# Attention that multiplies probabilities by values projected once per batch

### What does this kernel compute?

```python
h = _layernorm(x) * (1 + ca) + sa
q, k, v = h @ Wq.T, h @ Wk.T, h @ Wv.T
weights = softmax(q @ k.T / sqrt(128))
x = x + ga * (weights @ v)
h = _layernorm(x) * (1 + cb) + sb
probs = softmax(h @ router_w + router_b)      # the two largest of 8 are kept
shared = gelu(h @ sw1 + sb1) @ sw2 + sb2
mixed = sum over e of weight[e] * (gelu(h @ rw1[e] + rb1[e]) @ rw2[e] + rb2[e])
x = x + gb * (shared + mixed)
```

### What does the change do?

The values are projected once per batch from the modulated, transposed input, `ht`, which is now kept for two batches; VectorE copies them out of the bank `a_ps` into the place of the normalised input. The context takes the transposed probabilities as stationary side and the values as moving side, and so comes out by queries, ready for the residual: eight matmuls of 128 columns for one unit instead of four of 256. The out-projection, its copy on ScalarE, the constant row and its addition on GpSimd are gone. Two banks hold the contexts in turn. The residual and the second norm of a unit come one round earlier, and the second norms, the router steps, the weight copy and the transposes of the router's weights have new places in the engines' orders.

```diff
@@ -44,14 +44,15 @@
     WHOLE = 96
-    H2_LATE = ((B - 2, 1), (B - 1, 26))
+    H2_LATE = ((B - 2, 0), (B - 1, 26))
     LOGITS_LATE = ((B - 2, 14), (B - 1, 31))
+    VALUES_AT = {(1, 0): 0, (3, 0): 1, (HB * 2, HT - 1): 2, (U - 2, 0): 3}
+    ROUTE_ATTENTION = (6, 6, 6)
+    ROUTE_PASSAGE = 6
     NORM2_LAST = 20
...
     ROUTE_STEPS = 18
-    ROUTE_ATTENTION = (7, 6)
-    ROUTE_PASSAGE = 6
     ROUTE_AT = (0, 3, 2)
@@ -409,26 +397,15 @@
                 b, first = u // HB, u % HB == 0
-                if first and b:
-                    add_vrow(b - 1)
-                if u == U - 2:
-                    h2_split_lo(0)
-                    norm2(1)
-                if u == U - 1:
-                    add_vrow(B - 1)
                 if not first and b + 2 < B:
                     norm1(b + 2)
-                if u == 1:
-
-                    pool.wait_ge(wvt_ga_ready, 1)
-                    pool.wait_ge(cols1_ready, 1)
-                    pool.tensor_tensor(wvg[:], wvt_ga[:], ca1[:, :, None].to_broadcast([P, B, D]), ALU.mult).then_inc(wvg_ready, 1)
-                if u == U - 3:
-                    norm2(0)
+                if u in (U - 4, U - 2):
+                    norm2((u - U + 4) // HB)
+                if u in (U - 3, U - 1):
+                    h2_split_lo((u - U + 3) // HB)
                 if u >= 3:
...
                         weights_lo(e)
-            h2_split_lo(1)
             for b in range(2, B):
@@ -445,15 +422,16 @@
                     act.wait_ge(cols1_ready, 1)
-                else:
-                    act.wait_ge(ht_lo_ready, b)
-                    act.wait_ge(ht_hi_ready, b)
-                act.activation(ht, a_ps[:], ACT.Identity, scale=ca1[:, b:b + 1], bias=cols[:, SA, b:b + 1]).then_inc(ht_ready, 1)
+                if b >= 2:
+                    act.wait_ge(values_mm, b - 1)
+                    act.wait_ge(ht_lo_ready, b - 1)
+                    act.wait_ge(ht_hi_ready, b - 1)
+                act.activation(ht[:, b % 2], a_ps[:], ACT.Identity, scale=ca1[:, b:b + 1], bias=cols[:, SA, b:b + 1]).then_inc(ht_ready, 1)
                 act.wait_ge(ht_ready, b + 1)
...
                     act.wait_ge(ht_lo_ready, b - 1)
-                act.activation(ht_hi[:, b % 2], ht, ACT.Copy).then_inc(ht_hi_ready, 1)
+                act.activation(ht_hi[:, b % 2], ht[:, b % 2], ACT.Copy).then_inc(ht_hi_ready, 1)
@@ -519,20 +497,18 @@
                         q_split_hi(b + 1)
+                    if i == 0 and u == U - 2:
+                        router_exp(0)
                     if u < U:
                         exps(HT * u + i)
-                    if i == 0 and u == U - 2:
-                        router_exp(0)
-                if u >= 2:
-                    c_evict(u - 2)
-                if u in (U - 3, U - 1):
-                    h2_make((u - U + 3) // HB)
+                    if i == 0 and u in (U - 3, U - 1):
+                        h2_make((u - U + 3) // HB)
+                if u == U:
+                    weight_rows(0)
+                    router_exp(1)
                 if u == 0:
...
                     act.activation(wvt_ga[:], o_ps[:].rearrange("p (b d) -> p b d", b=B), ACT.Copy).then_inc(wvt_ga_ready, 1)
-                if u == 1:
-                    act.wait_ge(vrow_mm, 1)
-                    act.activation(vrow[:], c_ps[:].rearrange("p (b d) -> p b d", b=B), ACT.Copy).then_inc(vrow_ready, 1)
                 if 2 <= u < U:
@@ -636,6 +603,11 @@
                 dve.tensor_tensor(q_lo[:, b % 2, cs], ps, full(q_hi[:, b % 2, cs]), ALU.subtract).then_inc(q_lo_ready, 1)
+
+            def value_evict(b):
+
+                dve.wait_ge(values_mm, b + 1)
+                dve.tensor_copy(v_sb[:, b].rearrange("p t d -> p (t d)"), a_ps[:]).then_inc(values_ready, 1)
@@ -650,10 +622,9 @@
                 dve.wait_ge(rinv_ready, u + 1)
-                dve.wait_ge(attention_ready, u + 1)
-                dve.wait_ge(vrow_added, b + 1)
+                dve.wait_ge(context_ready, u + 1)
                 for t in range(t0, t0 + HT):
-                    i = dve.scalar_tensor_tensor(x1_sb[:, b, t], o_ps[:, (t - t0) * D:(t - t0 + 1) * D], rinv[:, b, t:t + 1],
+                    i = dve.scalar_tensor_tensor(x1_sb[:, b, t], x_ps[u % 2][:, (t - t0) * D:(t - t0 + 1) * D], rinv[:, b, t:t + 1],
                                                  x_sb[:, b, t], ALU.mult, ALU.add)
@@ -818,39 +788,42 @@
                     if u == U - 2:
-                        router_logits(0)
+                        route_on(ROUTE_ATTENTION[0])
                     if u == U - 1:
-                        route_on(ROUTE_ATTENTION[1])
-                    if u >= 3:
-                        row_sums(u - 3)
+                        route_on(ROUTE_ATTENTION[2])
+                    if u >= 2:
+                        row_sums(u - 2)
+                    if (u, 0) in VALUES_AT:
+                        value_evict(VALUES_AT[u, 0])
                     row_max(HT * u + 1)
                 else:
-                    row_sums(u - 3)
+                    row_sums(u - 2)
                 if u:
...
                         ht_split_lo(b + 1)
-                if u >= 3:
-                    residual(u - 3)
-                    stats2(u - 3)
+                    if (u, HT - 1) in VALUES_AT:
+                        value_evict(VALUES_AT[u, HT - 1])
+                if u == U - 2:
+                    route_on(ROUTE_ATTENTION[1])
+                if u >= 2:
+                    residual(u - 2)
+                    stats2(u - 2)
                 if not first and b + 3 < B:
...
                     set_up(u)
-                if u == U - 2:
-                    route_on(ROUTE_ATTENTION[0])
+                if u == U - 3:
+                    router_logits(0)
                 if u == U - 1:
-                    route_on(ROUTE_STEPS - sum(ROUTE_ATTENTION))
-            router_logits(1)
-            route = router_steps(1)
+                    router_logits(1)
+                    route = router_steps(1)
+            weights_t(0)
             route_on(ROUTE_PASSAGE)
...
                 norm2(2, t)
-            row_sums(U - 2)
             row_sums(U - 1)
-            residual(U - 2)
-            stats2(U - 2)
@@ -972,34 +946,36 @@
+            def values(b):
+
+                pe.wait_ge(wvt_ga_ready, 1)
+                pe.wait_ge(ht_ready, min(b + 2, B))
+                if b:
+                    pe.wait_ge(values_ready, b)
+                if b == B - 1:
+                    pe.wait_ge(h2_ready, 1)
+                for k in range(T):
+                    i = pe.matmul(a_ps[:, k * D:(k + 1) * D], ht[:, b % 2, k * P:(k + 1) * P], wvt_ga[:, b], start=True, stop=True)
+                i.then_inc(values_mm, 1)
+
             def context(u):
...
                 b = u // HB
-                pe.wait_ge(n_ready, b + 1)
+                pe.wait_ge(values_ready, b + 1)
                 pe.wait_ge(pt_ready, HT * (u + 1))
-                if u:
-                    pe.wait_ge(ct_ready, u)
-                else:
-                    pe.wait_ge(vrow_ready, 1)
-                for k in range(T):
-                    i = pe.matmul(c_ps[:, 0:HT * P], n_sb[:, b, k], pt_sb[:, u % 2, k], start=(k == 0), stop=(k == T - 1))
+                if u >= 2:
+                    pe.wait_ge(x1_ready, u - 1)
+                for t in range(HT):
+                    for k in range(T):
+                        i = pe.matmul(x_ps[u % 2][:, t * D:(t + 1) * D], pt_sb[:, u % 2, k, t * P:(t + 1) * P], v_sb[:, b, k],
+                                      start=(k == 0), stop=(k == T - 1))
                 i.then_inc(context_ready, 1)
-
-            def project_out(u):
-                b = u // HB
-                pe.wait_ge(ct_ready, u + 1)
-                if u == 0:
-                    pe.wait_ge(wvg_ready, 1)
-                else:
-                    pe.wait_ge(x1_ready, u)
-                for t in range(HT):
-                    i = pe.matmul(o_ps[:, t * D:(t + 1) * D], ct[:, t * P:(t + 1) * P], wvg[:, b], start=True, stop=True)
-                i.then_inc(attention_ready, 1)
...
                 pe.wait_ge(ht_ready, B)
+                pe.wait_ge(values_ready, B - 1 if b == 0 else B)
                 if b:
@@ -1056,27 +1032,23 @@
                         q_project(b + 1)
-                    if i == 0 and u == U - 2:
-                        router(0)
+                    if (u, i) in VALUES_AT:
+                        values(VALUES_AT[u, i])
+                    if i == 0 and u in (U - 3, U - 1):
+                        n2_transposes((u - U + 3) // HB)
                 if u == 0:
...
                     i.then_inc(wv_ga_transposed, 1)
-                if u == 1:
-
-                    pe.wait_ge(wvt_ga_ready, 1)
-                    pe.wait_ge(sa_c_ready, 1)
-                    for n in range(B):
-                        i = pe.matmul(c_ps[:, n * D:(n + 1) * D], sa_c[:, n], wvt_ga[:, n], start=True, stop=True)
```

(72 more changed lines are left out.)

### What did one profiled run look like?

How to read it: one execution, slowest core, us unless ns; L and a number is a source line. 1 busy time by engine, 2 the same in 40 slices (tenths; PEclk the granted TensorE clock), 3 DMA queues, 4 the chain that set the end, 5 groups by cost and what they waited for, 6 DMA issues and landing times.

```text
span 173.1 us, 2942 instructions
## 1 busy us (share of the span) xinstructions
PE 161.0 (93%) x781; PEld 132.1 (76%) x781; DVE 143.2 (83%) x395; ACT 135.5 (78%) x255; POOL 54.5 (32%) x62
## 2 busy tenths in 40 slices
PE   0599999999999987999999999999999999999992
PEld 0588888888889855877878877888888888788860
DVE  2897677765897699999589998989999899989941
ACT  2146998997969939999869679979978899978852
POOL 3246488764999602000087000076000000000000
PEclk9999999999999999999999999999999999999999
DMA  5980000000000292000194010059110068010001
GB/s 188 392 351 2 0 4 0 2 0 4 0 2 0 95 297 98 4 0 2 35 303 157 0 61 0 0 155 297 45 61 0 4 214 271 4 61 1 0 0 61
DMA packets 6751, 13.71 MB, mean 79 GB/s; under 512 B 920, under 2 KB 1328, under 8 KB 6480
## 3 DMA queue, kind: packets, MB, share of 16 engines
q1 hardware_dynamic: 6736, 13.54, 22.6%
HBM read 12.42 MB, written 1.11 MB: 78 GB/s over the span
## 4 chain that ended last, share of the span: by engine, by line
PE 81%; POOL 8%; DVE 6%; DMA 2%; issue 1%; ACT 0%; POOLq 0%; DVEq 0%
PE bank L931 22%; PE bank L933 21%; PE bank L932 21%; PE bank L985 4%; PE bank L972 3%; POOL rstd L363 2%; PE bank L942 2%; POOL w_lo L400 2%; POOL w_lo L401 2%; DMA x_sb<-x 2%; PE bank L1021 1%; PE bank L996 1%; DVE stats L602 1%; DVE x_sb L656 1%; PE bank L1037 1%
## 5 line engine op out<-in xcount | busy, mean ns | idle before, releaser
L549 ACT ACTIVATE p_sb<-bank,late_sb 128x512 f32<-128x512 f32 x72 | 49.1, 684 | 4.9 <-PE bank L933 3.7
L561 ACT ACTIVATE t_hi<-pt_sb 128x512 fp32r<-128x512 f32 x64 | 40.3, 630 | 10.0 <-DVE pt_sb L867 9.2
L875 DVE TENSOR_TENSOR t_lo<-pt_sb,t_hi 128x512 fp32r<-128x512 f32 x64 | 43.8, 685 | 1.9 <-ACT t_hi L561 1.7
L931 PE MATMUL bank<-t_hi,w_hi 128*128 128x512 f32 x72 | 29.4, 409 | 1.5 <-DVE t_lo L875 1.3
L931 PE MATMUL bank<-h_hi,w_hi 128*128 128x512 f32 x72 | 29.1, 404 | 0.0
L933 PE MATMUL bank<-h_hi,w_lo 128*128 128x512 f32 x72 | 28.5, 395 | 0.0
L933 PE MATMUL bank<-t_hi,w_lo 128*128 128x512 f32 x72 | 28.5, 395 | 0.0
L932 PE MATMUL bank<-h_lo,w_hi 128*128 128x512 f32 x72 | 28.4, 395 | 0.0
L932 PE MATMUL bank<-t_lo,w_hi 128*128 128x512 f32 x72 | 28.4, 395 | 0.0
L392 POOL TENSOR_TENSOR ex<-euler,le 128x32 f32<-128x32 f32 x2 | 12.8, 6418 | 40.6 <-DVE le L689 40.6
L867 DVE TENSOR_TENSOR pt_sb<-p_sb,wb_even 128x512 f32<-128x512 f32 x32 | 21.9, 684 | 1.6 <-ACT p_sb L549 1.6
(11 more groups left out here) (129 smaller groups left out, 271.2 us busy)
## 6 DMA issues: line engine op xcount, KB each, us to landing
wb_even<-wt_dram SPq DMA_DIRECT2D x16, 256.0 KB, 5.6
w_sb<-wt_dram SPq DMA_DIRECT2D x16, 256.0 KB, 4.7
w_sb<-w SPq DMA_DIRECT2D x2, 1152.0 KB, 7.9
x_sb<-x SPq DMA_DIRECT2D x4, 256.0 KB, 4.2
out<-x_sb SPq DMA_DIRECT2D x3, 256.0 KB, 2.0
early_sb<-early SPq DMA_DIRECT2D x1, 386.0 KB, 3.3
out<-x_sb SPq DMA_DIRECT2D x2, 128.0 KB, 1.7
late_sb<-late SPq DMA_DIRECT2D x1, 205.5 KB, 3.6
```

Source lines behind the costliest of these rows:

```text
L549: act.activation(act_sb[:, K % SL], hid_ps[K % AHEAD][:], ACT.Gelu, bias=b1[:, k // HC, k % HC:k % HC + 1]).then_inc(gelu_ready, 1)
L561: act.activation(t_hi[:, K % SL], src[:, K % SL], ACT.Copy).then_inc(t_hi_ready, 1)
L875: dve.tensor_tensor(t_lo[:, K % SL], src[:, K % SL], full(t_hi[:, K % SL]), ALU.subtract).then_inc(t_lo_ready, 1)
L931: pe.matmul(ps, lhs[0], rhs[0], start=start, stop=False)
```

### How long did it take before?

| | before |
|---|---|
| median of 3 runs | 174.81 us (174.26 to 174.82) |
| the profiled execution's own time | 175.09 us |
| its span | 173.1 us |
| TensorE matmul busy | 161.0 us (93%) |
| VectorE busy | 143.2 us (83%) |
| ScalarE busy | 135.5 us (78%) |
| GpSimd busy | 54.5 us (32%) |

### What did the forecast say?

The prediction took TensorE to bound the kernel where the change acts; some 0.4 us less work and 0.5 us of idle time won made 0.9 us less, so 173.9 us, range 172.7 to 175.2.

### Faster or slower?

Change in run time: -0.97%.

The kernel took 172.87 us (median of 4 runs, 172.83 to 173.14) against 174.64 us for the kernel before (one more run than in the table ahead, 174.26 to 174.82). The ratio is 0.9903 with an interval of 0.9888 to 0.9918: 1.77 us less. The spans of the two profiled executions are 171.1 and 173.1 us, of executions of 172.89 and 175.09 us; the second is 0.45 us above the median of its kernel.

A forecast was written before the change was run, and what follows sets the result against it.

The forecast's parts named there:

- TensorE's work falls by only some 0.4 us: On TensorE, 4.49 us of out-projections and row product go, value products add about 3.6 us and contexts 0.5 us.
- VectorE sets the pace in the passage, held by GpSimd's rstd: From attention to experts, VectorE waited 1.14 us for rstd before the late normalisation, then TensorE 0.97 us for t_lo.
- 0.5 us of idle time won: In the passage, VectorE about 1 us earlier, less part for a value copy and twelve router steps: 0.5 us won.
- VectorE's lead: In the passage from attention to the experts, VectorE was expected about 1 us earlier than before.
- GpSimd comes in time because it has lost the row additions: GpSimd loses four row additions; this lighter load was one reason for VectorE being about 1 us earlier in the passage.
- off the path: ScalarE's context copies and GpSimd's four row additions go, both claimed to lie off the path; no size given.
- The strongest way to the other side: Last units: VectorE's context waits delay TensorE 0.7 us twice, plus first values; about 175.6 us; chance of over 0.3% slower 0.19.
- The wait for the first values: Part of the case for a slower kernel: one added wait for the first values, with no size of its own.
- The part in the last units: Last attention units: VectorE waits for contexts, work queues behind, and TensorE's scores and weight transposes wait some 0.7 us twice.

### Why was the prediction right in its direction and short in its size?

The forecast was 173.9 us, some 0.9 less than before; the kernel took 172.87, 1.77 us less. The main cause is the passage from attention to the experts, and in it VectorE's order. From the first expert's first product to the second accumulation of expert results TensorE took 10.33 us before and 8.32 after. For that accumulation it waits for `t_lo`, the low part of the expert's activations, which VectorE makes. Before, VectorE waited 1.14 us for GpSimd's rstd (the reciprocal standard deviation) until it could normalise the third batch, with 1.8 us of other work queued behind: the seventh unit's residual and statistics and the weight copy. After, that work stands ahead of the normalisation. Moving it ahead in the kernel before, and nothing else, gave 173.63 us, 0.94 us less, and a passage of 9.14 us. Moving it back in the kernel after cost 0.9 us (173.79) and gave a passage of 8.98. So the order is about half of the 1.77 us; the work that is gone is 0.45.

**TensorE's work falls by only some 0.4 us: right.** By the chain's rows it is 0.45 us: out-projections and row product save 4.49 us, value products take 3.56 us, and the eight longer contexts 0.48. In the passage TensorE has 0.84 us less to do, in attention 0.39 more.

**VectorE sets the pace in the passage, held by GpSimd's rstd: right.** Two spare additions ahead of rstd in the kernel after made VectorE wait 1.69 us, lengthened the passage by 1.65 us and the kernel by 1.8.

**0.5 us of idle time won: this step failed; it was 1.3 us by the medians (1.77 less 0.45) and 1.55 by the two traces.** The prediction took VectorE to be 1 us earlier in the passage and let the value copy and the twelve router steps of the seventh unit take part of that back. The term that was too small is VectorE's lead: the second `t_lo` started 9.50 us after the first expert product before (65.20 less 55.70) and 7.49 after (63.50 less 56.01), so the lead was 2.0 us. Lines of both timelines, before and after:

```profile
65.20 0.68 DVE L875 TENSOR_TENSOR t_lo<-p_sb,t_hi 128x512 fp32r<-128x512 f32 x1
63.50 0.68 DVE L848 TENSOR_TENSOR t_lo<-p_sb,t_hi 128x512 fp32r<-128x512 f32 x1
```

Of what moved ahead the prediction named the weight copy and the router steps, but not the seventh unit's residual and statistics, 1.1 us of VectorE's work. By landmarks and the durations of the work between them, TensorE's waits fell by 1.17 us in the passage and by 0.30 behind it. Of the 0.30, 0.25 lie at the fourth accumulation, which starts 3.12 us behind the second before and 2.87 after; it starts 2.87 behind it also with VectorE's old order in the kernel after, and 3.12 with the order alone moved in the kernel before. Nothing was taken back in the seventh unit: from 41 to 57 us TensorE was busy throughout in the kernel after, while before it waited in this stretch 0.23 us for probabilities. What was taken back, 0.56 us, was for the first values, early in attention.

**GpSimd comes in time because it has lost the row additions: not enough.** The prediction called these additions off the path, and counted the lighter GpSimd among the reasons for VectorE's lead. They were on the path: the chain that ended last goes through the last of them, on GpSimd's queue ahead of rstd.

```profile
53.05 1.24 POOL x_sb L388
```

But with the new algebra and the old places of norms, router steps and copies the kernel took 177.43 us, slower than before. rstd was late there again, and VectorE waited 1.04 us, since GpSimd stood 3.15 us for ScalarE's weight parts. Without the new places the algebra gains nothing here.

**The strongest way to the other side** was that TensorE would wait, some 0.7 us twice in the last units, because VectorE waits for contexts with row maxima and router steps queued behind, and once more for the first values. The wait for the first values came: 0.56 us before the fifth scores, 0.55 or 0.56 in all four kernels with the new algebra, and none in the others. The part in the last units did not come in the changed kernel. With the new algebra in the old places it did: VectorE waited 1.19 us for a context, and TensorE 1.13 us for the last probabilities. Another wait of the kernel after, 0.46 us for the first probabilities, isn't the change's: with the algebra of before TensorE waited there 0.22 us in one trace and 0.42 in another, and with VectorE's old order in the kernel after not at all.

**An earlier rstd alone would not have shown this.** With rstd put before the split of the second batch's expert input on GpSimd, the kernel before took 174.47 us, hardly less, because one piece of VectorE's normalisation lasted 1394 ns instead of 338 beside that split. With the split also held back it took 173.61 us. The Trainium skill, SBUF — State Buffer, section "Who interferes with whom", says that VectorE and GpSimd share a pair of ports, and that a `tensor_scalar` that uses both pairs locks or waits for it for a whole instruction. The trace agrees: the piece that met the 1.27 us split was 1.06 us longer and ended 0.07 us behind it, and the others were not longer. That the piece used both pairs the trace doesn't show.

What stays open: the parts make no exact sum. With VectorE's old order in the kernel after, the passage is still 1.35 us shorter than before, 0.84 of it work; the other 0.5 came with an rstd that VectorE had not to wait for, and no run parts what made rstd early there. Which of the moved calls in attention keeps the last probabilities in time, and which one removes the 0.30 us behind the passage, was not tried one by one.

### What carries over to other kernels?

Where an engine waits for a small result of another, look at what stands behind the wait in its own queue: work that needs nothing from it belongs ahead of it, and here that order alone was worth 0.94 us. A change that takes work away shows its worth only with the queues laid out anew; here the same algebra in the old places cost 2.9 us. Price a lead at such a passage by shifting the suspected result by a known time, and see that the earlier result doesn't meet another instruction on shared ports.

### What did the runs show of the hardware that was not expected?

- **VectorE and GpSimd in each other's way.** One 128x128 `tensor_scalar` took 1394 ns beside a GpSimd subtraction of 1.27 us, where the middle of its eight is 338 ns.
- **The moving side halved costs little here.** A float32 context with sixteen records of 128 columns took 1.79 us, with eight of 256 columns 1.73: twice the weight loads cost 0.06 us.
- **A slow start that the clock column doesn't show.** TensorE's matmuls with 512 columns begin 0.43 us apart early in attention and later 0.23 us apart, near the factor of two between the clock's levels of 1.2 and 2.4 GHz, while the granted clock of 8 to 17 us reads 1.00 in both kernels; that the clock makes the difference is not shown. TensorE had been at work since 7.3 us with one pause of 0.38 us. The faster pace came at about 14.4 us in the trace of the kernel after, between 16.5 and 17.0 in that of the one before, and near 15.4 with VectorE's old order in the kernel after. An early one wins little: where it came by 15.0 us, TensorE then waited 0.22 to 0.46 us for the first probabilities, and where it came later it did not.
